# A decoder layer on one core: inverse norm of the routed queries moved from GpSimd to VectorE and ScalarE, and its parameter loads joined

### What is the reference?

```
def layer(x, ctx):                                   # x, ctx: 16 x 256 x 256, float32
    x = layernorm(x + window_attention(x, W_qkv, W_out))          # rotary, window 128, one look back
    x = layernorm(x + cross_attention(x, ctx, Wq, bq, Wk, bk, Wv, bv))
    q, k, v = (heads(x @ W.T + b) for W, b in routed weights)     # 16 heads of 16
    q_norm = q / norm(q, axis=-1)
    q = (q_norm + query_embedding) * softplus(temperature)
    h = softmax(q @ k.T / 4) @ v
    h = h * gate_factor(softmax(h @ Wr.T + br), softmax(h @ Ws.T + bs), top 3)
    return layernorm(x + (h @ Wp.T + bp))
```

### What was edited?

The eight steps `power` of a sequence leave GpSimd. VectorE takes the reciprocal of the sums of squares in place after it has formed them, ScalarE takes the square root of all 32 columns in one step, and `scaled` waits for that. The loads of parameters that stood in a row behind the weight chunks become one of all row vectors, one of the bias columns, one of the three cross weights, one of the three routed weights and one of the output and gate weights; they are issued as five steps `load` of SyncE's list in another order, with a semaphore for each, so each user waits for its own load. The places and offsets of all steps are new numbers. By them all five `load` steps stand ahead of the first packing.

```diff
-POW_COLUMNS = 4
-POW_STEPS = T * H3 // POW_COLUMNS
-ONCE = ("split", "soft")
+ONCE = ("split", "soft", "load")
 PLACES = {
...
+    "load": (-594.54, -586.85, -586.79, -581.44, -516.36),
-    "unit": (-30.25, -28.25, -17.92, -10.83, -7.05, -5.45, 3.74, 4.84, 24.38, 26.74, 30.1, 33.76),
-    "pack": (-19.59, 17.84, 28.43, 36.64),
+    "pack": (-35.56, -8.83, 25.72, 39.9),
+    "unit": (-33.59, -32.98, -13.14, -12.66, -10.82, -8.99, -8.72, 3.94, 18.78, 22.15, 23.83, 30.31),
-    "power": (167.93, 171.54, 174.72, 174.9, 176.85, 185.4, 187.52, 191.8),
+    "power": (175.52,),
...
-                for i, w in zip(range(len(chunks), N_CHUNKS), (fwq, fwk, fwv)):
-                    sp.dma_start(parts(i)[0], w.rearrange("(k p) n -> p k n", p=P)).then_inc(chunk_loaded[i], 16)
-                sp.dma_start(wout_s[:, :, :], w_out.rearrange("(k p) n -> p k n", p=P)).then_inc(w_loaded, 16)
-                sp.dma_start(temp_s[:, :], temperature.partition_broadcast(P)).then_inc(temp_loaded, 16)
-                sp.dma_start(c_t[:, :, :], columns(ctx_cols, 0)).then_inc(c_loaded, 16)
-                sp.dma_start(x1, rows(x, 0)).then_inc(x_again_loaded, 16)
-                for tile, w in zip(square.values(), (xwq, xwk, xwv)):
-                    sp.dma_start(tile[:, :, :], w.rearrange("(k p) n -> p k n", p=P)).then_inc(w_loaded, 16)
-                sp.dma_start(wp_gate[:, :, 0:C], fwp.rearrange("(k p) n -> p k n", p=P)).then_inc(w_loaded, 16)
-                sp.dma_start(wp_gate[:, :, C:C + NG], gate_w.rearrange("(k p) n -> p k n", p=P)).then_inc(w_loaded, 16)
-                for tile, v in zip(row.values(), (xbv, fbq, fbv, fbp, query_embedding)):
-                    sp.dma_start(tile[:, :], v.partition_broadcast(P)).then_inc(w_loaded, 16)
-                sp.dma_start(gate_bs[:, :], gate_b.partition_broadcast(P)).then_inc(w_loaded, 16)
-                for tile, v in zip(column.values(), (xbq, xbk, fbk)):
-                    sp.dma_start(tile[:, :], v).then_inc(w_loaded, 16)
+                    if name == "load" and i == 0:
+                        sp.dma_start(vectors_s[:, :], vectors.partition_broadcast(P)).then_inc(vectors_loaded, 16)
+                        sp.dma_start(columns_s[:, :, :], bias_columns).then_inc(columns_loaded, 16)
+                    elif name == "load" and i == 1:
+                        sp.dma_start(wout_s[:, :, :], w_out.rearrange("(k p) n -> p k n", p=P)).then_inc(wout_loaded, 16)
+                    elif name == "load" and i == 2:
+                        sp.dma_start(cross_ws[:, :, :, :], cross_w.rearrange("s (k p) n -> p s k n", p=P))\
+                            .then_inc(cross_w_loaded, 16)
+                        sp.dma_start(c_t[:, :, :], columns(ctx_cols, 0)).then_inc(c_loaded, 16)
+                    elif name == "load" and i == 3:
+                        sp.dma_start(x1, rows(x, 0)).then_inc(x_again_loaded, 16)
+                        sp.dma_start(x2_kept[:, :, :, :], routed_w.rearrange("s (k p) n -> p s k n", p=P))\
+                            .then_inc(chunk_loaded[len(chunks)], 16)
+                    elif name == "load" and i == 4:
+                        sp.dma_start(wp_gate[:, :, :], wp.rearrange("(k p) n -> p k n", p=P)).then_inc(wp_loaded, 16)
...
-                    elif name == "power":          # GpSimd
-                        pool.wait_ge(ss_done, b + 1)
-                        some = slice(i * POW_COLUMNS, (i + 1) * POW_COLUMNS)
-                        nc.gpsimd.tensor_tensor(q_inv[:, some], q_ss[:, some], power[:, some], ALU.pow)\
-                            .then_inc(q_inv_done, 1)
+                    elif name == "power":          # ScalarE
+                        act.wait_ge(ss_done, b + 1)
+                        nc.scalar.activation(q_inv[:, :], q_ss[:, :], ACT.Sqrt).then_inc(q_inv_done, 1)
...
-                        nc.vector.tensor_reduce(q_ss[:, :], z[:, 1, :, :].rearrange("p t (h d) -> p (t h) d", d=D3),
-                                                AX.X, ALU.add).then_inc(ss_done, 1)
+                        mark(nc.vector.tensor_reduce(q_ss[:, :], z[:, 1, :, :].rearrange("p t (h d) -> p (t h) d", d=D3),
+                                                     AX.X, ALU.add))
+                        settled()
+                        nc.vector.reciprocal(q_ss[:, :], q_ss[:, :]).then_inc(ss_done, 1)
                     elif name == "scaled":
-                        dve.wait_ge(q_inv_done, (b + 1) * POW_STEPS)
+                        dve.wait_ge(q_inv_done, b + 1)
```

More of the change, by code:

```diff
@@ L63 @@
 PLACES = {
-    "cT": (-98.88,),
-    "split": (-61.47, -51.22, -49.58, -49.06, -39.4, -31.85, -20.09, -16.13, -9.2, -5.66, -4.51, 0.09, 13.92),
-    "xT": (-40.54,),
-    "unit": (-30.25, -28.25, -17.92, -10.83, -7.05, -5.45, 3.74, 4.84, 24.38, 26.74, 30.1, 33.76),
-    "pack": (-19.59, 17.84, 28.43, 36.64),
-    "scores": (0, 16.73, 29.42, 40.45, 40.94, 55.47, 60.29, 79.07),
-    "mask": (4.98, 22.33, 33.51, 43.4, 47.43, 60.51, 66.2, 83.46),
-    "norm": (13.74, 30.38, 36.33, 45.19, 52.81, 57.07, 75.87, 79.54),
@@ L111 @@
-    "sum3": (383.75,),
-    "gate_exp": (434.16,),
-    "norm3": (438.49,),
+    "load": (-594.54, -586.85, -586.79, -581.44, -516.36),
+    "split": (-54.24, -50.88, -50.53, -45.66, -40.84, -28.56, -20.38, -16.91, -16.02, -12.14, -0.43, 4.68, 19.24),
+    "xT": (-41.04,),
+    "pack": (-35.56, -8.83, 25.72, 39.9),
+    "unit": (-33.59, -32.98, -13.14, -12.66, -10.82, -8.99, -8.72, 3.94, 18.78, 22.15, 23.83, 30.31),
+    "scores": (0, 13.31, 24.36, 37.22, 40.56, 55.44, 58.74, 76.65),
+    "mask": (5.97, 17.83, 29.99, 43.06, 44.4, 56.1, 67.12, 81.65),
@@ new lines @@
+    "exp": (13.14, 19.8, 34.15, 41.53, 45.91, 60.05, 72.28, 84.05),
+    "norm": (13.18, 20.7, 30.94, 39.73, 46.49, 62.93, 74.63, 81.07),
+    "turn": (30.64, 34.64, 42.23, 50.64, 61.77, 69.54, 84.99, 91.58),
+    "values": (37.55, 38.48, 54.11, 54.55, 79.45, 79.68, 93.89, 93.9),
+    "cT": (53.83,),
+    "y": (56.02, 60.69, 70.59, 78.76, 93.1, 97.87, 104.66, 106.42),
+    "norm1": (64.91,),
+    "soft": (94.78, 114.64, 170.12),
+    "xq": (102.92,),
+    "x1T": (107.15,),
+    "xk": (113.75,),
@@ new lines @@
+    "cross_scores": (126.91,),
+    "cross_values": (129.29,),
+    "cross_norm": (130.93,),
+    "xv": (132.96,),
+    "stack_k": (135.04, 137.91, 151.89, 153.97),
+    "cross_turn": (144.58,),
+    "z1": (155.31,),
+    "norm2": (155.56,),
+    "stack_q": (163.57, 170.9, 173.07, 203.53),
+    "x2T": (164.56,),
+    "fq": (170.21,),
+    "squares": (172.57,),
+    "power": (175.52,),
+    "z2": (176.85,),
+    "fk": (182.13,),
+    "fqT": (184.49,),
+    "scaled": (196.21,),
+    "m_scores": (215.24, 216.83, 224.51, 224.91, 240.87, 247.16, 252.84, 253.63),
@@ new lines @@
+    "m_max": (215.37, 215.94, 222.1, 222.54, 240, 245.42, 250.95, 252.03),
+    "m_turn": (227.59, 246.81, 258.74, 276.49),
+    "fv": (229.39,),
+    "v_copy": (231.02,),
+    "m_exp": (245.5, 247.61, 261.67, 262.22, 284.41, 290.52, 293.93, 301.84),
+    "m_again": (249.12, 249.22, 264.5, 265.04, 290.01, 296.7, 301.6, 307.17),
+    "m_back": (250.6, 298.32, 314.12, 316.67),
+    "m_values": (255.2, 289.93, 301.71, 322.32),
+    "hT": (330.77,),
+    "ffn": (349.45, 349.89),
+    "factor": (354.26,),
@@ L114 @@
+    "gate": (364.43,),
+    "sum3": (388.3,),
+    "norm3": (407.42,),
+    "gate_exp": (466.42,),
 }
 LATER = {
[L116 to L147, removed]
+    "tensor": {"cT": -0.47, "cross_norm": 35.22, "cross_values": 17.85, "exp": 0.85, "factor": -0.53, "ffn": 0.04,
+               "fk": -0.69, "fq": 0.72, "fqT": 18.36, "gate": -7.39, "gate_exp": -1.62, "hT": 0.41, "load": 1.22,
+               "m_again": -0.63, "m_back": 10.57, "m_exp": -0.91, "m_scores": 1.33, "mask": -42.66, "norm": 1.6,
+               "norm2": 17.01, "pack": -0.54, "soft": 24, "split": 8.19, "squares": 22.08, "stack_q": -51.75,
+               "turn": 0.84, "unit": -0.19, "v_copy": -0.56, "values": 3.36, "x1T": 3.3, "x2T": 0.2, "xT": 1.39,
+               "xk": 0.2, "xq": 12.09, "xv": -3.71, "y": -5.52, "z1": 0.35, "z2": -20.59},
@@ new lines @@
+    "vector": {"cT": 0.13, "cross_turn": 0.49, "factor": 12, "fq": -0.96, "fqT": 18.36, "fv": -0.32,
+               "gate": -14.44, "m_back": 10.34, "m_max": 3, "m_scores": 40.11, "m_turn": -0.17, "m_values": 33.49,
+               "mask": -4.65, "norm": 2.57, "norm1": 38.22, "norm2": 2.36, "pack": -0.31, "power": -38.65,
+               "scaled": -7.66, "soft": 4.8, "stack_k": -1.41, "stack_q": -7.03, "sum3": -18.29, "v_copy": 38.37,
+               "values": 40.09, "x1T": 7.22, "x2T": 0.08, "xk": 1.09, "xq": 7.94, "xv": -4.04, "y": 21.72,
+               "z1": -55.21, "z2": -30.26},
@@ new lines @@
+    "scalar": {"cT": 1.77, "cross_norm": 3.95, "cross_turn": -1.88, "cross_values": 19.62, "exp": -5.3,
+               "factor": -11.6, "ffn": -2.01, "fk": -5.8, "fq": 0.01, "fqT": 11.82, "gate_exp": -106.23,
```

(102 more changed lines are left out.)

### What does the profiler show before the change?

The page is one execution under the profiler, slowest core; times in us unless marked ns, Lnnn a source line. Parts: engine busy times, 40 slices in busy tenths (PEclk is TensorE's granted clock), DMA queues, the critical chain, the costliest instruction groups (busy, mean ns, idle before and its releaser), DMA issues.

```text
span 1179.3 us, 28939 instructions
## 1 busy us (share of the span) xinstructions
PE 1129.1 (96%) x9152; PEld 935.2 (79%) x9152; DVE 887.0 (75%) x2842; ACT 673.9 (57%) x2066; POOL 587.8 (50%) x921
## 2 busy tenths in 40 slices
PE   3899999999999999999999999999999999999964
PEld 3788888888888888888888888888888888887642
DVE  5545677678778787877778777787877778787875
ACT  3556546666565665646566565555656556566433
POOL 4544737455554644546364454635545464554130
PEclk9899999999999999999999999999999999999988
DMA  8321232313223231322332132232223223221220
GB/s 279 89 55 46 54 90 64 87 44 77 58 56 85 78 79 38 93 57 64 86 78 69 42 89 63 66 86 78 56 55 85 61 73 77 59 67 53 55 64 28
DMA packets 81303, 85.04 MB, mean 72 GB/s; under 512 B 12802, under 2 KB 68226, under 8 KB 81154
## 3 DMA queue, kind: packets, MB, share of 16 engines
q1 hardware_dynamic: 81156, 83.20, 27.6%
HBM read 19.96 MB, written 4.19 MB: 20 GB/s over the span
## 4 chain that ended last, share of the span: by engine, by line
PE 92%; SPq 3%; DVE 2%; issue 1%; POOL 1%; DMA 1%; ACT 1%; POOLq 0%; DVEq 0%; ACTq 0%
PE bank L589 15%; PE y_bank L645 9%; PE bank L599 8%; PE bank L620 7%; PE bank L631 6%; PE bank L741 5%; PE bank L610 5%; PE bank L571 5%; PE bank L552 4%; PE bank L608 4%; PE bank L729 3%; PE bank L712 3%; PE bank L535 3%; PE bank L759 2%; PE bank L633 2%; PE bank L685 2%
## 5 line engine op out<-in xcount | busy, mean ns | idle before, releaser
L505 POOL TENSOR_SCALAR probs<-probs,row_inv 128x128 f32<-128x128 f32 (+1 forms) x512 | 211.5, 434 | 197.3 <-DVE row_inv L999 196.6
L498 POOL TENSOR_TENSOR qk_rot<-qk_rot,rope_sin 128x512 f32<-128x512 f32 x128 | 175.3, 1370 | 233.5 <-DVE rope_sin L980 233.4
L804 ACT ACTIVATE probs<-scores,neg_max 128x128 f32<-128x128 f32 (+1 forms) x512 | 226.1, 447 | 39.3 <-DVE neg_max L991 37.2
L1007 DVE TENSOR_REDUCE m_max<-bank 128x2 f32<-128x512 f32 x256 | 162.2, 680 | 50.8 <-PE bank L712 50.8
L991 DVE CUSTOM_DVE_ANT_0 scores<-bank,mask_s 128x128 f32<-128x128 f32 (+1 forms) x512 | 151.0, 349 | 38.6 <-PE bank L610 38.3
L860 ACT ACTIVATE m_probs<-bank 128x512 f32<-128x512 f32 x256 | 136.6, 595 | 55.0 <-PE bank L729 51.1
L521 POOL TENSOR_TENSOR q_inv<-q_ss,power 128x4 f32<-128x4 f32 x128 | 128.4, 1020 | 57.3 <-DVE q_ss L1099 57.3
L815 ACT ACTIVATE probs_t<-bank 128x384 f32<-128x384 f32 x256 | 110.8, 487 | 63.9 <-PE bank L620 63.9
L979 DVE TENSOR_TENSOR qk_rot<-bank,rope_s 128x512 f32<-128x512 f32 x128 | 87.6, 684 | 56.9 <-PE bank L589 56.6
L589 PE MATMUL bank<-x_t_high,wqkv_high 128*128 128x256 f32 x512 | 113.9, 304 | 13.2 <-DVE x_t_low L930 13.2
L645 PE MATMUL y_bank<-wout_s,o_t 128*128 128x256 f32 x512 | 126.4, 379 | 0.0
(11 more groups left out here) (177 smaller groups left out, 2405.8 us busy)
## 6 DMA issues: line engine op xcount, KB each, us to landing
qk_t<-qk_rot SPq DMA_DIRECT2D x256, 128.0 KB, 2.5
fk_parts<-fk_high SPq DMA_DIRECT2D x128, 64.0 KB, 2.1
fq_parts<-fq_high SPq DMA_DIRECT2D x128, 64.0 KB, 2.1
x_in<-in_x_cols SPq DMA_DIRECT2D x16, 256.0 KB, 3.1
c_t<-in_ctx_cols SPq DMA_DIRECT2D x16, 256.0 KB, 3.3
z<-in_x SPq DMA_DIRECT2D x16, 256.0 KB, 2.8
fk_parts<-fk_low SPq DMA_DIRECT2D x64, 64.0 KB, 2.1
fq_parts<-fq_low SPq DMA_DIRECT2D x64, 64.0 KB, 2.1
```

The lines of the kernel that those rows point to most:

```text
L498: nc.gpsimd.tensor_tensor(tile, tile, rope_sin[n % 2][:, :], ALU.add).then_inc(rot_done, 1)
L505: ins = nc.gpsimd.tensor_scalar(tile, tile, row_inv[:, n % STAT_SLOTS, t:t + 1], 1.0, ALU.mult, ALU.mult)
L804: ins = nc.scalar.activation(probs[:, n % P_SLOTS, lo:hi], scores[:, n % S_SLOTS, lo:hi], ACT.Exp, bias=neg_max[:, at, t:t + 1], scale=-1. ...
L1007: nc.vector.tensor_reduce(m_max[:, quad % 2, at:at + 2], both(ring.bank("m_scores", b, m)), AX.X, ALU.max, negate=True).then_inc(m_max_don ...
```

### How fast was the old version?

| what | us |
|---|---|
| time, median of 3 runs | 1178.89 |
| time of the profiled execution | 1181.08 |
| its span | 1179.3 |
| TensorE matmuls busy | 1129.1 (96%) |
| VectorE busy | 887.0 (75%) |
| ScalarE busy | 673.9 (57%) |
| GpSimd busy | 587.8 (50%) |
| GpSimd, the 128 powers (L521), mean 1020 ns | 128.4 |
| ScalarE, one 128x16 exponential or logarithm (L790), mean | 0.212 |
| ScalarE, table loads in the whole execution, three | 3.9 |
| TensorE's longest waits: for `x_t_low` in the first stretch | 13.2 |
| for the first packing (`qk_t`) | 8.7 |

### What happened to the run time?

Run time stayed within half a per cent, down by 0.28%.

| | before | after |
|---|---|---|
| median of 20 runs each, us | 1181.44 (1178.69 to 1185.14) | 1178.32 (1176.88 to 1180.17) |
| ratio | | 0.9972, 95% interval 0.9963 to 0.9980 |
| profiled execution: its time, its span, us | 1181.08, 1179.3 | 1179.13, 1177.3 |
| TensorE, VectorE, ScalarE, GpSimd busy, us | 1129, 887, 674, 588 | 1131, 888, 719, 465 |

The kernel became 0.28% faster, about 3.1 us. The median of before that stands ahead of the prediction is that of three runs; in twenty it is 2.5 us higher, so the ratio tells more than a difference to 1178.89.

The account below looks back on a forecast made before the run. The prediction took TensorE to bound the middle (177 to 1061 us), leaving gains only in head and tail: 1178.9 - 4.5 (tail) - 3 (packing) - 1 (clock) = 1170.4 us. It predicted 1170.5 us, range 1164 to 1178.

Parts of the forecast that it names:

- the tail: Last sequence: powers' 7.96 us replaced by about 2.2 us takes 5.7 us out of the chain; 4.5 us counted.
- the head: Before the middle: thirteen fewer load issues let the first packing go earlier; 3 us counted, plus 1 us for TensorE's clock.
- the middle: From 177 to 1061 us: TensorE is full, so no gain; new places may move it a few microseconds either way.
- ScalarE's function table: Each sequence: square root and exponential exchange it twice; held hidden, as ScalarE is busy 528.32 of 884 us in the middle.
- The strongest way to a slower kernel: Table exchanges, 41 us in all; if TensorE waits for half in the middle, about 1191 us; slower by over 0.2%: 0.09.
- the earlier packing: Head: first packing, issued at 26.00 us, goes out up to 4.3 us earlier; 3 us counted.
- the clock: Head: TensorE comes back sooner to full clock; 1 us counted.
- the bytes that lie ahead: Head: load bytes stay the same and queue ahead of the packing, so 3 us counted of up to 4.3.
- The square root itself: Tail: a small ScalarE step of 0.21 us after a 1.28 us table load; about 2.2 us with reciprocal and hand-overs.
- The new places of the steps: Middle: new places for all steps may move it either way by a few microseconds; nothing counted in the sum.

### Why the prediction got the direction right and the size wrong

It forecast 1170.5 us, 8.4 us faster: 4.5 us in the tail, 3 + 1 us in the head, and nothing lost in the middle. The kernel became 3.1 us faster (0.9972 of the time before, 0.9963 to 0.9980).

**The middle was the step that failed.** The prediction said that ScalarE's function table, exchanged twice in each sequence, stays hidden, since ScalarE is busy for only 528.32 of 884 us, and so it put this exchange at nothing. The main cause of the missing gain is this exchange. The load that brings the exponential's table back (1.28 us) stood directly ahead of the exponential that reads out the PSUM bank which TensorE's output and gate step takes next, and it stretched the eight matmuls of that step from 2.11 to 2.66 us. TensorE, which had no idle time there before, lost about half a microsecond per sequence. The distance from one sequence to the next is 69.93 us with the reload at that place and 69.39 us with the square root replaced by a copy that needs no table (ratio 0.9913 in place of 0.9972). It is 69.37 us with both table loads kept and the reload moved into ScalarE's idle time right behind the square root (1172.75 us, ratio 0.9921). The last number decides it: the same loads, even a little more ScalarE work, and 5.6 us less time. The free 36% of ScalarE were no protection, since what counts is not the share of busy time but which instruction the load delays. The strongest way to a slower kernel, as the prediction named it, was therefore the real mechanism; its price, half of 41 us, was too high, as one of the two loads cost nothing and the other 0.55 of its 1.28 us.

The Trainium skill, page "ScalarE: Activation LUTs", section "Table sets: the hidden batching unit", says that exponential and square root lie in different sets and that their alternation pays a load on each change. The trace agrees: 16 loads ahead of the square roots, 15 ahead of the exponentials of the routed attention. The section gives about 2.7 us for each load; here each took 1.283 us and the instruction behind it started at once, and the measurement decides.

**The head was right in its mechanism; that its size came out is partly luck.** The prediction counted 3 us for the earlier packing and 1 us for the clock. The kernel after reached VectorE's split of the fifth sequence's input 3.95 us sooner (210.19 in place of 214.14 us), and with the loads joined alone, in the old order of steps, it came 3.6 us sooner. But two kernels with the same head as the kernel after reached it at 211.06 and 211.45 us, and one with the head of before at 213.05, so the gain was 1.6 to 3.95 us. The packing was issued 4.7 us earlier, and its data let TensorE start 3.1 us earlier, close to the 3 us. It now goes out at 21.29 us, 0.4 us after the rotated halves are ready (20.87 us), so still fewer issues could hardly give more. The other 1.6 us fit the prediction's point on the bytes that lie ahead: the load of the output and gate weights, issued at 17.97 us, took 9.1 us to land, so the earlier packing ran beside loads that were still under way, while before the DMA engines had fallen to 51 GB/s between 27 and 28 us. No run tests this apart.

The 1 us for the clock stands on no run of its own. The granted clock between 29.5 and 59 us rose from 0.84 to 0.93 of full, nearer to the higher of the two levels, 2.4 GHz, and TensorE had stood idle for 4.95 us ahead of it and not for 8.68. The shorter wait isn't shown to be the reason: the clock was 0.93 after 6.7 us of idle time with the loads joined alone, and 0.88 after 3.9 us with the copy.

**The tail was too large.** The prediction took 5.7 us out of the chain and counted 4.5 of them. The square root itself was as quick as forecast: it ended at 1123.05 us, 1.9 us after the last sum of squares. But VectorE, which needs it, had by then begun four maxima of the routed scores, waited 0.32 us for ScalarE's `fk_high` and corrected `fk_low`, and it reached the multiply at 1125.68 us. So the 8.0 us from the sum's end to the multiply became 4.5, and 3.5 us left the chain there in place of 5.7. The wait moved from GpSimd to VectorE's own queue.

From the last sum to the end it is 56.9 us in place of 59.9, a gain of 3.0, at the same granted clock of 0.85 in this stretch. Single traces carry this figure, and they differ. At 0.85 too, the kernel with the reload moved took 58.2 us, and the one with the powers given back to GpSimd in the new order 59.4. With only the loads joined, where the arithmetic is that of before, the stretch took 63.8 us at a clock of 0.75. So the tail gained 1.2 to 3.0 us at a like clock, not 4.5.

The sum that the traces give is -3.95 (head) + 4.47 (middle) + 0.52 (approach to the last sequence) - 3.0 (tail) = -2.0 us in the profiled spans; the medians of twenty runs differ by 3.1 us. The new places of the steps, which the prediction left open, gave the middle about 0.1 us per sequence: 69.46 to 69.53 us in the three kernels with the old order, 69.37 and 69.39 us in the two with the new order and no costly reload.

What stays open: how much of the tail the table loads cost. With the copy in place of the square root the kernel took 54.5 us from the last sum to the end, 2.4 less than the kernel after, but its granted clock there was 0.91 and not 0.85, and no run held the clock fixed.

### What carries over to other kernels?

An engine's low busy share doesn't hide a table exchange when another engine is full: look up which instruction stands right behind each load, whose buffer it frees, and who takes that buffer next. Where two functions of different tables must alternate, a tiny call of the coming function, put where ScalarE idles, pays for the load in advance (here it gave back 5.6 us of 1178 for one instruction). And when a long step leaves a chain, look at the queue of the engine that waited for it: its own next steps may have moved ahead of the result.

### What did the runs show of the hardware?

- A table load took 1283 ns, and the square root behind it started at once: load at 541.53 us, square root at 542.82 us. Two loads that began 1.54 us apart (540.18 and 541.72 us in the kernel with the reload moved), with a 0.23 us square root between them, took the same 1.28 us each.
- A power on GpSimd took 1.02 us for 128x4 values; ScalarE's square root of 128x32 took 0.23 us and VectorE's reciprocal of them 0.35 us. The 128.4 us of powers that left GpSimd gave next to nothing to the middle: 69.47 us per sequence with the arithmetic alone changed, 69.53 us before.
- SyncE's issues are not even: most take 0.43 to 0.8 us, but while the parameter loads fill the DMA engines (busy for 89% of the first 29.5 us before, 97% after) some take about 3 us, before (3.37 us for an 8 KB load) and after (3.19 and 3.06 us). With thirteen issues fewer, the last load's issue ended 4.7 us earlier (20.82 in place of 25.52 us).
